# GNN and mixture-of-experts kernel: the second aggregation as a two-tile pipeline, logits from centred rows, routing tables in 16-bit and on 32 partitions

## What was changed

In the count stage the flag is computed from PSUM before the one-hot keys are cast and before the first one-hots are built; seven batches of low tiles are built before window 3, and later ones every third window; the variances are taken at window 22. In the second aggregation VectorE handles tile t's scaling and squares together with tile t-1's normalising and centring. The rows are only centred for the transpose (`xc`); ScalarE multiplies them by the inverse deviation for the store, and the logits' difference is multiplied by it before the exponential. Transposes run two tiles behind. The rests of the first two weight pieces are made inside the loop from a rounded copy, and the top-2 search runs in three parts of 4, 4 and 2 tiles. The routing one-hots are built from 16-bit keys in four groups of five, the tables of blocks on 32 partitions and turned by two small matmuls, and the first gather reads its indices directly from their table.

```diff
@@ -332,8 +339,15 @@
 
         FIRST_CONSTS, LOW_CONSTS, SEL_CONSTS, CONSTS = 3, 6, 21, 31
         AHEAD = 3
-        DEG_0, ROW_0, COLS_0, TAKE_0, DINV_0, VARIANCES, DEG_1, SCL_0, ROW_1 = 17, 21, 24, 27, 30, 31, 33, 34, 37
-        DINV_MADE = (1, 3, 4)
+        DEG_0, ROW_0, VARIANCES, COLS_0, TAKE_0, DINV_0, DEG_1, SCL_0, ROW_1 = 17, 21, 22, 24, 27, 30, 33, 34, 37
+        DINV_MADE = (2, 3, 4)
+        FIRST_REST = (3, 5)
+        GROUPS_MADE = [5] + [2 * t + 4 for t in range(1, NT)]
+        RSTD_MADE = [2 * t + 7 for t in range(NT - 1)] + [2 * NT + 4]
+        TOP_PARTS = ((0, 4, 7), (4, 8, 1), (8, 10, 0))
+        FIRST_TOP = 7
+        GROUP_TILES = 5
+        EARLY_LOW, LOW_0, LOW_STEP = 7, 5, 3
         CHUNK_PAIRS = [(lo + w) // PAIR for lo, w in NCH]
         CHUNK_TILES = [(lo // P, (lo + w) // P) for lo, w in NCH]
 
...
@@ -533,11 +554,12 @@
                                          in_=rows_out[0:n, a, :], in_offset=None, bounds_check=N - 1, oob_is_err=False,
                                          compute_op=ALU.add).then_inc(rows_put, 16)
 
-            pool.wait_ge(slots_ready, 1)
             pool.wait_ge(st_xn[0], 16 * (NT // 2))
             pool.wait_ge(st_xn[1], 16 * (NT // 2))
             pool.wait_ge(st_gates, 32)
-            fetch(0)
+            pool.wait_ge(slots_ready, 1)
+            g.indirect_dma_start(out=grow[:, 0, :], **rows_at(xn_rows, idx_all[:, 0, :], 0)).then_inc(gath_a, 16)
+            g.indirect_dma_start(out=grow[0:SB, 1, :], **rows_at(xn_rows, idx_all[:, 0, :], 1)).then_inc(gath_b, 16)
             pool.wait_ge(st_x2, 16 * NT)
             pool.wait_ge(slots_ready, 2)
             aim(0)
@@ -674,16 +696,36 @@
                 hidden(HG - 1, c)
                 round_y(c - 1)
             round_y(NZ - 1)
-            for t in range(NT + 4):
-                if t < NT:
-                    act.wait_ge(o_read, t + 1)
-                    s.activation(sq[:, t % 2, :], zn[:, t % 2, :], ACT.Square).then_inc(sq_out, 1)
-                if t >= 4:
-                    act.wait_ge(xnT_ps, t - 3)
-                    s.activation(xnT[:, t % 2, :], ps[:, 2 + t % 2, :], ACT.Copy).then_inc(xnT_done, 1)
-                if t in (NT, NT + 1):
-                    act.wait_ge(o_ps, NT)
-                    round_weights((W0A, W1A)[t - NT], 1)
+            def make_xn(t):
+                if t >= 2:
+                    act.wait_ge(st_xn[t % 2], 16 * (t // 2))
+                act.wait_ge(rsqrt_out, RSTD_MADE[t])
+                s.activation(xn2[:, t % 2, :], xc[:, t % 2, :], ACT.Copy, scale=rstd[:, t:t + 1]).then_inc(xn_done, 1)
+
+            def copy_xnT(t):
+                act.wait_ge(xnT_ps, t + 1)
+                s.activation(xnT[:, t % 2, :], ps[:, 2 + t % 2, :], ACT.Copy).then_inc(xnT_done, 1)
+
+            for t in range(NT):
+                act.wait_ge(o_read, t + 1)
+                s.activation(sq[:, t % 2, :], zn[:, t % 2, :], ACT.Square).then_inc(sq_out, 1)
+                if t >= 2:
+                    copy_xnT(t - 2)
+                    make_xn(t - 2)
+                if t == FIRST_REST[0]:
+                    act.wait_ge(ld_raw[W0A], 16)
+                    s.activation(first_r[:, :], raw[W0A][:, :], ACT.Copy).then_inc(first_round, 1)
+                if t == FIRST_REST[1]:
+                    act.wait_ge(ld_raw[W1A], 16)
+                    act.wait_ge(rested[W0A], 1)
+                    s.activation(first_r[:, :], raw[W1A][:, :], ACT.Copy).then_inc(first_round, 1)
+            copy_xnT(NT - 2)
+            make_xn(NT - 2)
+            act.wait_ge(o_ps, NT)
+            round_weights(W0A, 1)
+            copy_xnT(NT - 1)
+            make_xn(NT - 1)
+            round_weights(W1A, 1)
 
             act.wait_ge(exp_in, 1)
             s.activation(tops[:, 3, :], tops[:, 2, :], ACT.Exp).then_inc(exp_out, 1)
...
@@ -802,21 +844,24 @@
             def pair_one_hots(w):
                 one_hots(slots[:, w % SETS, :, :], kw[:, w * K:(w + 1) * K, :]).then_inc(oh_ready, 1)
 
+            LOW_1 = LEAD + EARLY_LOW * BATCH
+            assert all(min(ET, LOW_1 + (max(w - LOW_0, -1) // LOW_STEP + 1) * BATCH) >= min(ET, LEAD + w // 2 * BATCH)
+                       for w in range(AHEAD, NW))
             low_tiles(0, LEAD)
             v.wait_ge(selected, 1)
-            then(V.tensor_copy(kw[:, :, :], ps[:, 2, 0:NW * K].unsqueeze(2).broadcast_to([P, NW * K, 2])))
-            pair_one_hots(0)
-            then(V.tensor_scalar(fits[:, 0, :], kw[:, :, 0], HW + 0.5, None, ALU.is_lt))
-            V.scalar_tensor_tensor(fits[:, 1, :], kw[:, :, 0], 0.5, fits[:, 0, :], ALU.is_gt, ALU.mult).then_inc(fits_ready, 1)
-            V.tensor_copy(run_table[0:1, :], ps[0:1, 1, 0:NW]).then_inc(table_ready, 1)
+            then(V.tensor_scalar(fits[:, 0, :], ps[:, 2, 0:NW * K], HW + 0.5, None, ALU.is_lt))
+            V.scalar_tensor_tensor(fits[:, 1, :], ps[:, 2, 0:NW * K], 0.5, fits[:, 0, :], ALU.is_gt, ALU.mult).then_inc(fits_ready, 1)
             v.wait_ge(consts, CONSTS)
             V.tensor_tensor(rows_f[0:1, 0, :], ps[0:1, 1, 0:NW], limit[0:1, :], ALU.is_gt)
-            pair_one_hots(1)
+            then(V.tensor_copy(kw[:, :, :], ps[:, 2, 0:NW * K].unsqueeze(2).broadcast_to([P, NW * K, 2])))
             v.wait_ge(fits_ps, 1)
             then(V.tensor_reduce(rows_f[0:1, 1, 0:1], ps[0:1, 3, 0:NW * K], AX_X, ALU.add))
             then(V.tensor_scalar(rows_f[0:1, 1, 1:2], rows_f[0:1, 1, 0:1], float(NE), None, ALU.not_equal))
             then(V.tensor_scalar(rows_f[0:1, 0, :], rows_f[0:1, 0, :], rows_f[0:1, 1, 1:2], None, ALU.max))
+            V.tensor_copy(run_table[0:1, :], ps[0:1, 1, 0:NW]).then_inc(table_ready, 1)
             V.tensor_reduce(uneven[0:1, 0:1], rows_f[0:1, 0, :], AX_X, ALU.max).then_inc(table_ready, 1)
+            for w in range(2):
+                pair_one_hots(w)
             for w in range(2, AHEAD):
                 pair_one_hots(w)
             v.wait_ge(table_ready, 2)
@@ -860,8 +905,11 @@
 
             with v.If(is_uneven == 0):
                 for w in range(AHEAD, NW):
-                    if w % 2 == 0 or w == AHEAD:
-                        low_tiles(LEAD + (w // 2 - 1) * BATCH, LEAD + w // 2 * BATCH)
+                    if w == AHEAD:
+                        low_tiles(LEAD, LOW_1)
+                    if w >= LOW_0 and (w - LOW_0) % LOW_STEP == 0:
+                        begin = LOW_1 + (w - LOW_0) // LOW_STEP * BATCH
+                        low_tiles(begin, begin + BATCH)
                     if w >= SETS:
                         v.wait_ge(c_built, w - SETS + 1)
                     pair_one_hots(w)
...
@@ -998,42 +1046,68 @@
                 V.scalar_tensor_tensor(zn[:, t % 2, :], ps[:, 4 + t % 3, :], dinv[:, t:t + 1], b2b[:, :], ALU.mult,
                                        ALU.add).then_inc(o_read, 1)
 
-            def make_xn(t):
-                if t >= 2:
-                    v.wait_ge(st_xn[t % 2], 16 * (t // 2))
-                    v.wait_ge(xnT_ps, t - 1)
-                V.tensor_scalar(xn2[:, t % 2, :], xt[:, t, :], mv[:, t, 0:1], pow_out[:, t % 2, G:G + 1], ALU.subtract,
-                                ALU.mult).then_inc(xn_done, 1)
-
-            def statistics(t):
+            def square_sums(t):
+                v.wait_ge(sq_out, t + 1)
+                then(V.tensor_reduce(pow_in[:, t % 2, :], sq[:, t % 2, :].rearrange("p (g f) -> p g f", g=G), AX_X, ALU.add))
+                V.tensor_scalar(pow_in[:, t % 2, :], pow_in[:, t % 2, :], NORM_EPS ** 2, None, ALU.max).then_inc(rsqrt_in, 1)
+
+            def normalise(t):
+                groups = zn[:, t % 2, :].rearrange("p (g f) -> p g f", g=G)
+                v.wait_ge(rsqrt_out, GROUPS_MADE[t])
+                then(V.tensor_tensor(groups, groups, pow_out[:, t % 2, :].unsqueeze(2).broadcast_to([P, G, GROUP]), ALU.mult))
+
+            def centre(t):
+                v.wait_ge(ld_xre[t % 4], 16 * (t // 4 + 1))
+                then(V.tensor_tensor(xt[:, t, :], x_re[:, t % 4, :], zn[:, t % 2, :], ALU.add))
                 then(V.bn_stats(st6[:, t, :], xt[:, t, :]))
                 then(V.bn_aggr(mv[:, t, :], st6[:, t, :]))
-                return V.tensor_scalar(pow_in[:, t % 2, G:G + 1], mv[:, t, 1:2], LN_EPS, None, ALU.add)
-
-            V.memset(pow_in[:, :, :], 1.0)
-            take_z(0)
+                V.tensor_scalar(var[:, t:t + 1], mv[:, t, 1:2], LN_EPS, None, ALU.add).then_inc(rsqrt_in, 1)
+                if t >= 2:
+                    v.wait_ge(xnT_ps, t - 1)
+                    v.wait_ge(xn_done, t - 1)
+                V.tensor_scalar(xc[:, t % 2, :], xt[:, t, :], mv[:, t, 0:1], None, ALU.subtract).then_inc(xc_done, 1)
+
+            def rest_first(n):
+                piece = (W0A, W1A)[n]
+                m, half = PLACE[piece]
+                v.wait_ge(first_round, n + 1)
+                V.tensor_tensor(w_l[:, m, half, :], raw[piece][:, :], first_r[:, :].bitcast(F32), ALU.subtract).then_inc(rested[piece], 1)
+
```

(204 more changed lines are left out.)

36 lines of the change are left out of this document (18 added, 18 removed).

## The computation

```python
def reference(x, src, dst, W1, b1, W2, b2, wg, w0, w1, wo):   # x 1250x512, 21250 edges, E=16 experts, K=2
    x = x + gnn(layernorm(x))
    return x + ffn(layernorm(x))

def gnn(x):
    deg = segment_sum(ones, dst); dinv = rsqrt(deg)
    norm = dinv[src] * dinv[dst]
    conv = lambda x, W, b: segment_sum(x[src] * norm[:, None], dst) @ W + b
    z = conv(relu(conv(x, W1, b1)), W2, b2)               # W1 512x2048, W2 2048x512
    zk = z.reshape(n, 8, 64)
    return (zk / maximum(sqrt(sum(zk * zk, axis=2)), 1e-12)).reshape(n, 512)

def ffn(x):
    logits = x @ wg                                        # 512x16
    top_vals, top_idx = top_k(logits, 2)
    dense_w = sum(one_hot(top_idx) * softmax(top_vals)[..., None])
    for e in range(16):                                    # w0, w1 512x1024, wo 1024x512
        out += dense_w[:, e:e + 1] * ((silu(x @ w0[e]) * (x @ w1[e])) @ wo[e])
    return out
```

## The kernel as it stood

| what | value |
|---|---|
| time, median of 3 runs | 879.93 us (877.33 to 881.18) |
| profiled execution: its time, its span | 879.95 us, 878.2 us |
| granted TensorE clock, mean over the span | 0.966 |
| busy: TensorE matmul, VectorE, ScalarE, GpSimd | 812.5, 619.7, 425.5, 262.1 us |
| busy tenths of TensorE in slices 18, 19, 20 of 40 | 9, 7, 2 |

### Its profile

How to read it: one execution, slowest core, us unless ns; L and a number is a source line. 1 busy time by engine, 2 the same in 40 slices (tenths; PEclk the granted TensorE clock), 3 DMA queues, 4 the chain that set the end, 5 groups by cost and what they waited for, 6 DMA issues and landing times.

```text
span 878.2 us, 18833 instructions
## 1 busy us (share of the span) xinstructions
PE 812.5 (93%) x7260; PEld 722.7 (82%) x7301; DVE 619.7 (71%) x907; ACT 425.5 (48%) x611; POOL 262.1 (30%) x274
## 2 busy tenths in 40 slices
PE   1999989999999999997289999999999999999994
PEld 0667877777777777787289999999999999999994
DVE  6996475666656666678978586677867779778882
ACT  1733223344433444113156566556756666766761
POOL 4030010000000000331124454536345465555553
PEclk9999999999999999997579999999999999999998
DMA  4000200111011100644189877778888798888921
GB/s 140 1 2 1 97 1 1 48 48 48 0 48 48 48 0 0 228 144 152 39 284 382 279 215 246 257 263 273 246 250 266 268 292 243 272 278 277 299 78 19
DMA packets 73553, 133.42 MB, mean 152 GB/s; under 512 B 8364, under 2 KB 12792, under 8 KB 73524
## 3 DMA queue, kind: packets, MB, share of 16 engines
q1 hardware_dynamic: 66980, 119.85, 40.6%
q0 software_dynamic: 6544, 13.18, 6.5%
HBM read 122.69 MB, written 12.54 MB: 154 GB/s over the span
## 4 chain that ended last, share of the span: by engine, by line
PE 38%; issue 18%; POOL 18%; DMA 13%; DVE 9%; ACT 2%; POOLq 2%; SPq 0%; DVEq 0%; ACTq 0%
DMA out<-rows_out,idx_put 12%; PE ps L1356 8%; PE ps L1345 7%; POOL held L499 7%; PE ps L1257 5%; PE ps L1402 5%; PE ps L1342 4%; PE ps L1359 3%; POOL idx_now L507 3%; DVE slots L798 2%; POOL grow L511 2%; POOL grow L510 2%; POOL idx_put L524 2%; PE ps L1387 1%; POOL out L532 1%
## 5 line engine op out<-in xcount | busy, mean ns | idle before, releaser
L1041 DVE TENSOR_TENSOR w_l<-raw,w_r 128x2048 bf16<-128x2048 f32 x96 | 217.8, 2283 | 1.6 <-ACT w_r L665 1.6
L665 ACT ACTIVATE w_r<-raw 128x2048 fp32r<-128x2048 f32 x96 | 181.3, 1907 | 1.6 <-DMA raw<-in_L_ffn_wo 1.6
L1471 PE MATMUL ps<-xT_l,w_r 128*128 128x0 bf16 x1024 | 155.8, 232 | 0.0
L1473 PE MATMUL ps<-xT_r,w_l 128*128 128x0 bf16 x1024 | 154.6, 234 | 0.0
L1466 PE MATMUL ps<-xT_r,w_r 128*128 128x224 f32 x1024 | 146.7, 286 | 2.4 <-DVE xT_l L1145 2.3
L1466 PEld LDWEIGHTS ps<-xT_r,w_r 128*128 128x128 f32 x1024 | 126.0, 194 | 1.0 <-issue 0.5
L1158 DVE TENSOR_TENSOR h_f<-ps,sil 128x448 f32<-128x448 f32 x64 | 39.9, 624 | 97.4 <-PE ps L1473 97.2
L1471 PEld LDWEIGHTS ps<-xT_l,w_r 128*128 128x128 bf16 x1024 | 96.7, 98 | 3.0
L1473 PEld LDWEIGHTS ps<-xT_r,w_l 128*128 128x128 bf16 x1024 | 97.9, 97 | 0.1
L465 POOL TENSOR_TENSOR pow_out<-pow_in,minus_half 128x9 f32<-128x9 f32 (+1 forms) x11 | 18.7, 1696 | 264.6 <-DVE pow_in L1021 261.5
L499 POOL TENSOR_TENSOR held<-ones 128x1 f32<-128x1 f32 x65 | 65.2, 1004 | 99.3 <-DVE rows_out L1180 96.7
(11 more groups left out here) (258 smaller groups left out, 1589.8 us busy)
## 6 DMA issues: line engine op xcount, KB each, us to landing
raw<-in_L_ffn_w SPq DMA_DIRECT2D x64, 1024.0 KB, 6.2
raw<-in_L_ffn_wo SPq DMA_DIRECT2D x32, 1024.0 KB, 7.1
raw<-in_L_gnn_W SPq DMA_DIRECT2D x16, 512.0 KB, 4.0
x_in<-in_x SPq DMA_DIRECT2D x1, 2304.0 KB
x_re<-in_x SPq DMA_DIRECT2D x9, 256.0 KB, 2.9
xn_rows<-xn SPq DMA_DIRECT2D x9, 256.0 KB, 2.4
out<-xt SPq DMA_DIRECT2D x9, 256.0 KB
grow<-xn_rows,idx_now POOLq DMA_INDIRECT x34, 6.1
```

Source lines behind the costliest of these rows:

```text
L665: s.activation(w_r[:, m, half, :], raw[piece][:, :], ACT.Copy).then_inc(rounded[piece], 1)
L1041: V.tensor_tensor(w_l[:, m, half, :], raw[piece][:, :], w_r[:, m, half, :].bitcast(F32), ALU.subtract).then_inc(rested[piece], 1)
L1471: T.matmul(into(j).shape_from_register(wide), w_top[:, mat, half, 2 * lo + 1:2 * (lo + P):2], xT_l[:, k, :].shape_from_register(wide), sta ...
L1473: last = T.matmul(into(j).shape_from_register(wide), w_l[:, mat, half, lo:lo + P], xT_top[:, k, 1:2 * SLOTS:2].shape_from_register(every_o ...
```

## Measured

Change in run time: -0.7%.

The changed kernel took 873.64 us (median of 4 runs, 873.1 to 874.22) beside 880.28 us of the kernel before (4 runs, 877.33 to 881.18): a ratio of 0.993, 95% interval 0.9909 to 0.9951. It is faster, by 6.6 us (0.7%); the forecast was 870.5 us. The profiled execution took 873.29 us, its span is 870.6 us.

What follows compares the result with a forecast made beforehand. The prediction took dependency chains to bound the kernel around the change. Savings of 2.5 + 5.5 + 0.9 + 0.6 = 9.5 us gave a forecast of 870.5 us, between 866 and 876.

Steps and rivals of the forecast that it cites:

- The count stage: Before the first aggregation: one-hot builds and most of a cast leave the flag's path, low tiles fill VectorE's standing; 2.5 us saved.
- The loop of the second aggregation: Two weight rests and the first top-2 share go into this loop and leave VectorE about 1 us late.
- The tail: From the last tile to the routed one-hots: transposes skip the square root, most top-2 work comes earlier; 5.5 us saved.
- The place one-hots: First place one-hot to the gather's index copy: 16-bit groups shorten VectorE's part, 20 small matmul pairs remain; 0.9 us saved.
- The first gather: At the gather before the expert blocks: the copy and a hold leave it; 0.6 us saved.
- The long expert loop: The expert blocks after routing: should neither add to the 9.5 us saved nor take it back.
- The strongest other side: Second aggregation: late VectorE makes TensorE wait for centred rows every tile, ending near 882 us; slower by over 0.5%: 0.03.

## Afterwards

### Why the prediction was right, and which of its terms missed

**The main cause.** By the two profiled executions the first expert matmul comes 7.7 us earlier, and the rest of the span is unchanged. The 7.7 us are: 2.4 us that the count stage ends earlier, 1.5 us in which TensorE's clock happened not to drop, 6.4 us between the scaling of the last tile and the routed one-hots, 1.1 us from there to the first expert matmul, less 3.7 us by which the second aggregation takes longer. The shorter tail behind the last tile is the largest part. Most of it comes from the new order, with transposes two tiles behind: with rows transposed after scaling, in this order, that tail took 17.01 us instead of 20.99. No run took apart how much of this each piece of the order gives, apart from the search for the two largest. What the centred rows buy is that the loop ahead of the tail does not pay for it. With the scaled rows transposed instead, and ScalarE's scaling put ahead of its squares, the loop from the first to the last tile's scaling took 58.36 us instead of 50.46, and the kernel 883.55 us in one run, more than the 879.91 us of the kernel before beside it.

**The count stage (forecast 2.5 us): right.** With the old count stage in the new kernel the time was 876.58 us, and TensorE began the first aggregation 70.98 us into the span; after, it begins at 68.32 us, before at 70.71 us. Of the 2.4 us, 1.06 are the earlier first count matmul and 1.3 the stretch of the windows. Three other kernels with the same count stage began the first aggregation at 67.65 to 67.81 us, so up to 3.1 us is possible. I named the filled standing time of VectorE; the runs show that this alone decides nothing: with only the old order of low tiles, or only the old place of the variances, the stretch from the first count matmul to the first aggregation matmul stayed at 46.6 us (after 47.07, before 48.40). Undoing either one costs nothing; which one, or the new order around the flag, gives the 1.3 us stays open.

**The loop of the second aggregation (forecast: VectorE about 1 us late, and no other cost): this step failed.** VectorE was 0.8 us late for the last tile, as forecast: with the first part of the top-2 search taken out of the loop it was on time. But from the first to the last tile's scaling pass 3.7 us more. Two tiles' transposes and logits, 0.44 and 0.80 us for each at full clock, moved from behind the last aggregated tile to ahead of it, on TensorE, which paces most of this loop at 5.89 us a tile: 2.5 us; and the first transpose waited about 0.4 us for its rows. With the transposes one tile later the stretch shrank by 1.69 us, these 1.24 us of one tile and the wait. I counted the work taken from the tail as saved and forgot that it comes back in the loop.

**The tail (forecast 5.5 us with the lateness taken off, 6.5 without): near.** From the last tile's scaling to the routed one-hots pass 14.58 us instead of 20.99, so 6.4 us fewer. Three other kernels with the same code there took 15.6 to 16.0 us, as TensorE's clock fell earlier: 5.0 to 5.4 us are the safer figure. The staged top-2 search is worth only 1.45 us of it, and 0.7 us after its price in the loop. Centred instead of scaled rows are worth 1.0 to 2.4 us of it: the tail took 17.01 us with the scaled ones.

**The place one-hots (forecast 0.9 us): too small.** From the first of them to the index table pass 3.9 us instead of 5.7. I took the pairs of small matmuls to be TensorE's own pace. They followed VectorE: before, a pair started every 0.25 us; after, the pairs of a group start 0.11 us apart, and a group is ready every 0.65 us. The keys and block one-hots ahead of them took 0.3 us more, as the token number is now multiplied in there. The lines of VectorE after, from 420 to 425 us (busy us, mean ns of one; before, an oh_place took 328 ns twenty times and the oh_block 825 ns):

```profile
L1169 DVE TENSOR_TENSOR oh_place<-place,place_key 128x1120 f16<-128x1120 f16 x4 | 2.7, 733 | 0.0
L1166 DVE TENSOR_TENSOR oh_block<-bidx_h,block_key 128x640 f16<-128x640 f16 x1 | 0.5, 491 | 0.0
L1167 DVE TENSOR_TENSOR oh_block<-oh_block,tok 128x640 f16<-128x640 f16 x1 | 0.5, 491 | 0.0
```

The Trainium skill, page "VectorE: DVE Perf Modes", section "Mode 2×_1P — pack two bf16 into one 32-bit read", has two results per cycle for 16-bit operands that lie side by side. The trace agrees in direction, not in size: the same 640 elements took 491 ns with 16-bit operands and 825 ns with 32-bit ones.

**The first gather (forecast 0.6 us): too large.** From the index table to the landed second half pass 6.71 us before and 7.01 after, and 6.1 to 6.9 us in the other six kernels, all with the new gather. That spread lies in the landing. The start of the two gathers on GpSimd does not spread: the first comes 1.15 to 1.16 us behind the table in all seven kernels that read it directly, and came 0.94 us behind it before, with the copy and the hold; the second comes 2.72 us behind it instead of 2.87. So taking both out saved 0.15 us and not 0.6. What GpSimd does in the 1.16 us the profile does not show.

**The long expert loop (forecast: no change): right,** 434.38 us before and 434.49 after to the end of the span.

**The sum.** Forecast were 9.5 us. The first expert matmul came 7.7 us earlier, of which 1.5 us are the clock, so 6.2 us belong to the change in these two executions. That the time fell well inside the range is in part luck: the missing 3.7 us of the loop were met by 1.9 us from the place one-hots, where 0.9 was forecast, and by the clock. The medians differ by 6.6 us; the profiled executions' times by 6.66 us and their spans by 7.6 us. What lies outside the span was 1.75 us before and 2.7 after, and 1.8 to 3.4 us in the six other kernels. Why it varies was not tried.

**The strongest other side** was that TensorE would wait for centred rows at every tile. It waited about 0.4 us at the first and for no other inside the loop; behind the last aggregated tile it waited 0.9 us. With ScalarE's scaling put in that path it did wait, 6.6 us in four waits, and the kernel was slower than before.

### What to carry to other kernels

Work that is moved out of a serial tail into a loop is free only if the engine that does it is not the one that paces the loop; count it there, at the loop's clock. Feed a consumer the earliest value that it can use, and put the per-row scaling behind it where the mathematics allows: here two tiles' distance was enough for centred rows, and not for rows that also waited 1.3 us for a square root and a scaling, and 3.4 us in two of the tiles. Two changes that each give the same engine lead need not add up, and a single profiled execution can hide or invent 1 to 1.5 us through the clock, so compare stretches with equal code first.
